# Regrouping the TensorE stages of a windowed channel-attention layer by tile form, with another beginning

### What is the reference?

```python
xn  = group_norm(x, 32 groups)
qkv = conv1x1(xn, w_qkv) + b_qkv                    # 64 -> 192 channels
qkv = depthwise_conv3x3(qkv, w_dw, pad 1) + b_dw
# per window n and head h, channels c, d in 16, pixels x, y in 64
q, k, v = windows(qkv)
attn = softmax(einsum('nhcx,nhdx->nhcd', q, k) * temperature, axis=d)
o    = einsum('nhcd,nhdx->nhcx', attn, v)
gate = gelu(einsum('nhcx,yx->nhcy', v, w_mlp) + b_mlp)
out  = x + conv1x1(unwindow(o * gate), w_proj) + b_proj
```

### What does the change do?

- The steps' order on TensorE: the scores are followed at once by the first gates where a step has any; the mix units are issued as two and then six in a row; the second gates stand ahead of the application of the probabilities, which is followed by the next scores. Depthwise units are cut as 0 and 3, or 2 and 1.
- Mix units 3 and 11 of a chunk go to `pair_ps`, the banks of the transpose and projection, and VectorE empties them.
- The scores of a step a = 2 no longer wait for the last `gate_biased`; the next masking on VectorE waits for `gate_done`. The bank of a score matmul is `h ^ b` instead of `h`.
- The beginning: `dw` is built in 8 units of 8 products from four row tiles of 32 rows (each with its copy of the taps, `hot` spread over 128 partitions) into four banks, emptied with 1536 elements a partition at a time; the square-root table is loaded and the edges of T padded earlier; `normalise` of the first chunk is done in halves; its mix units use four PSUM buffers instead of two; the load of the edges moves behind the x bands on SyncE's queue.

```diff
 NEG = -3.0e38
 TAP_ROWS = 32
-PX = 4
+PX = 2
+TILES = P // TAP_ROWS
+BUILDS = HW // (PX * TILES)
 
 
 def units():
 
-    order = [("build", n) for n in range(HW // PX)] + [("mean", 0), ("var", 0)]
-    order += [("mix", 0, g) for g in range(COLS)] + [("dw", 0, v) for v in range(3 * HALF // SPLIT)]
+    order = [("mean", 0), ("var", 0)]
+    order += [("dw", 0, v) for v in range(3 * HALF // SPLIT)]
     for i in range(STEPS):
-        order += fillers(i)
+        order += [unit for unit in fillers(i) if not aside(unit)]
     return {name: at for at, name in enumerate(order)}
+
+
+def aside(unit):
+
+    return unit[0] == "mix" and unit[2] % 8 == 3
 
...
-        hot_b = z[0:TAP_ROWS].rearrange("p c w -> p (c w)")[:, 0:HW * K].rearrange("p (x k) -> p x k", k=K)
+        hot_b = patches[:].rearrange("p b w k -> p (b w k)")[:, 0:BUILDS * PX * K].rearrange("p (x k) -> p x k", k=K)
         loaded = qkv[:].rearrange("p a k w c -> p (a k w c)").rearrange("p (r w) -> p r w", w=W)
         first = [loaded[:, n * BAND:(n + 1) * BAND] for n in range(6)] + [staged[:, n] for n in range(2)]
 
-        work = [psum("work0", [P, 2, 512]), psum("work1", [P, 2, 512])]
-        pair_ps = psum("pair_ps", [P, 2, 512])
+        unit_ps = psum("unit_ps", [P, 4, 512])
+        rest_ps = psum("rest_ps", [P, 4, 512])
+        banks = [unit_ps, rest_ps]
+        work = [unit_ps[:, 0:2], unit_ps[:, 2:4]]
+        quarter = [half[:, 2 * m:2 * m + 2] for half in banks for m in range(2)]
+        pair_ps = rest_ps[:, 0:2]
         turn_ps, proj_ps = pair_ps[:, 0], pair_ps[:, 1]
-        score_ps = psum("score_ps", [P, 2, 512])
+        score_ps = rest_ps[:, 2:4]
         gate_ps = score_ps[:, :, BATCH * C:]
...
+        def evacuate_first(engine, copy, g):
+
+            engine.wait_ge(first_full[g % 4], g // 4 + 1)
+            copy(z[0:NPATCH, :, 4 * g:4 * g + 4].rearrange("p c (b t) -> p c b t", t=2),
+                 quarter[g % 4][0:NPATCH, :, 0:2 * QKV].rearrange("p t (b c) -> p c b t", b=2)
+                 ).then_inc(first_free[g % 4], 1)
+
...
+        def evacuate_aside(engine, copy, n, g):
+
+            engine.wait_ge(aside_full, (n - 1) * 2 + g // 8 + 1)
+            copy(z[0:NPATCH, :, 4 * g:4 * g + 4].rearrange("p c (b t) -> p c b t", t=2),
+                 pair_ps[0:NPATCH, :, 0:2 * QKV].rearrange("p t (b c) -> p c b t", b=2)).then_inc(aside_free, 1)
 
...
                 sp.dma_start(first[n], halves[0, :, n * BAND:(n + 1) * BAND, :]).then_inc(x_in[n], 16)
+            sp.wait_ge(x_in[BANDS - 1], 16)
+            sp.dma_start(z[NPATCH:K].rearrange("p c w -> p (c w)"), edges[0]).then_inc(edges_in, 16)
             prefill(0)
             prefill(1)
             load_t(1)
...
-            act.dma_start(tap_w[0:TAP_ROWS], taps).then_inc(taps_in, 16)
-            act.dma_start(hot_b, hot).then_inc(taps_in, 16)
+            act.dma_start(tap_w[:], taps).then_inc(taps_in, 16)
+            act.dma_start(hot_b, hot).then_inc(hot_in, 16)
             act.dma_start(consts[:], weights).then_inc(consts_in, 16)
-            act.dma_start(z[NPATCH:K].rearrange("p c w -> p (c w)"), edges[0]).then_inc(edges_in, 16)
...
+            def evacuate_build(m):
+
+                act.wait_ge(built, m + 1)
+                px = PX * TILES
+                copy(dw[0:K, :, m * px:(m + 1) * px].rearrange("p c (r x) -> p c r x", x=PX),
+                     banks[m % 2][0:K, :, 0:PX * QKV].rearrange("p r (x c) -> p c r x", x=PX)).then_inc(dw_ready, 1)
 
...
-            for n in range(HW // PX):
-                evacuate_build(n)
+            for m in range(BUILDS):
+                evacuate_build(m)
+            act.wait_ge(zeroed, 1)
+            nc.scalar.activation(small[:, 6:7], zeros[:, 0:1], ACT.Sqrt)
             act.wait_ge(x_in[0], 16)
             act.wait_ge(x_in[1], 16)
             copy(T[:, 1:, 1:1 + W], loaded[:, 0:BAND + 1]).then_inc(first_copied, 1)
             deviation(0)
-            act.wait_ge(zeroed, 1)
             for g in range(0, COLS, 2):
-                evacuate_mix(act, copy, 0, g)
+                evacuate_first(act, copy, g)
             for v in range(0, 6, 2):
                 evacuate_dw(act, copy, 0, v)
             tables = 0
...
-                if a == 2:
+                if a >= 2:
                     v_up(i)
                     exponent(i)
                     if more:
-                        evacuate_dw(act, copy, n, 0)
-                if a == 3:
-                    exponent(i)
-                    if more:
-                        evacuate_dw(act, copy, n, 3)
-                    v_up(i)
+                        evacuate_dw(act, copy, n, 3 * a - 6)
                 if (n, a) == (BANDS - 1, 2):
                     deviation(1)
                 now = gelus_in(i)
...
                 dve.wait_ge(scores_done, i + 1)
+                if i % 2 or i == 0:
+                    dve.wait_ge(gate_done, min(i + 2, STEPS) if i else 1)
                 if i:
                     dve.wait_ge(probs_t_ready, i)
                 over = [P, 2, BATCH, C]
...
             variance(0)
             normaliser(0)
-            pads(0)
-            normalise(0, 0)
-            normalise(0, 1)
+            for at in (0, COLS // 2):
+                for b in range(2):
+                    normalise(0, b, at, COLS // 2)
             for g in range(1, COLS, 2):
-                evacuate_mix(dve, copy, 0, g)
+                evacuate_first(dve, copy, g)
             pads(1)
             normalise(1, 0)
             normalise(1, 1)
...
+                if a == 2:
+                    gate_up(i + 1)
+                if a < 2 and i:
                     residual(i - 1)
                 divide(i)
                 turn(i)
-                if now:
-                    if i:
-                        residual(i - 1)
+                if a >= 2:
+                    residual(i - 1)
+                if n < CHUNKS and a < 2:
+                    evacuate_aside(dve, copy, n, 8 * a + 3)
+                if now and (a == 3 or i == 0):
                     gate_up(now[1])
                 if n < CHUNKS and a == 2:
                     evacuate_dw(dve, copy, n, 1)
...
+            def build_dw(m):
+
+                if m > 1:
+                    pe.wait_ge(dw_ready, m - 1)
+                for x in range(PX):
+                    for r in range(TILES):
+                        rows = slice(r * TAP_ROWS, (r + 1) * TAP_ROWS)
+                        last = nc.tensor.matmul(banks[m % 2][0:K, r, x * QKV:(x + 1) * QKV],
+                                                hot_b[rows, m * PX + x, :], tap_w[rows, 0], start=True, stop=True)
+                last.then_inc(built, 1)
 
...
+            def mix_aside(i, n, g):
+
+                pe.wait_ge(v_t_ready, i + 1)
+                if i:
+                    pe.wait_ge(out_ready, i)
+                mix_group(pair_ps, g).then_inc(aside_full, 1)
+
+            def mix_first(g):
+
+                if g >= 4:
+                    pe.wait_ge(first_free[g % 4], g // 4)
+                if g == 0:
+                    pe.wait_ge(half_ready, 1)
+                    wait_free(pe, ("mean", 0))
+                    wait_free(pe, ("var", 0))
+                if g == COLS // 2:
+                    pe.wait_ge(patches_ready, 1)
+                mix_group(quarter[g % 4], g).then_inc(first_full[g % 4], 1)
 
...
-                    pe.wait_ge(gate_biased, max(j for m in range(i) for j in gates_in(m)) + 1)
+                    pe.wait_ge(gate_biased, max(j for m in range(i) for j in gates_in(m)) + 1 - (i % BATCHES == 2))
                 for g in range(BATCH):
                     q, k = windows(i, g)[:, 0], windows(i, g)[:, 1]
                     for b in range(2):
                         pair = slice(b * C, (b + 1) * C)
                         for h in range(2):
                             rows = slice(h * HW, (h + 1) * HW)
-                            last = nc.tensor.matmul(score_ps[pair, h, g * C:(g + 1) * C], q[rows, pair], k[rows, pair],
+                            last = nc.tensor.matmul(score_ps[pair, h ^ b, g * C:(g + 1) * C], q[rows, pair], k[rows, pair],
                                                     start=True, stop=True)
                 last.then_inc(scores_done, 1)
 
...
             def gates(j, i):
 
-                pe.wait_ge(masked, i + 1)
+                if j == gates_in(i)[1]:
+                    pe.wait_ge(masked, i + 1)
                 if j:
                     pe.wait_ge(gate_biased, j)
                 if j // BATCHES > i // BATCHES:
...
                     pe.wait_ge(out_ready, i)
+                if i % BATCHES < 2 and i // BATCHES + 1 < CHUNKS:
+                    pe.wait_ge(aside_free, i // BATCHES * 2 + i % BATCHES + 1)
                 for g in range(BATCH):
                     for h in range(2):
                         at = slice((2 * g + h) * HW, (2 * g + h + 1) * HW)
                         for b in range(2):
                             rows = slice(b * C, (b + 1) * C)
```

(102 more changed lines are left out.)

### Where does the old version spend its time?

One profiled execution on the slowest core, in us unless ns is written; L12 is line 12 of the kernel. 1 busy time (PEld: TensorE's weight loads), 2 busy tenths in 40 slices (PEclk: granted clock), 3 DMA queues, 4 the chain that ended last, 5 costly groups with the idle time before them and its releaser, 6 DMA issues.

```text
span 712.7 us, 32309 instructions
## 1 busy us (share of the span) xinstructions
PE 652.1 (91%) x14984; PEld 571.6 (80%) x14984; DVE 511.4 (72%) x788; ACT 494.7 (69%) x637; POOL 0.3 (0%) x5
## 2 busy tenths in 40 slices
PE   3995879999999999997999999999999999999964
PEld 2994768888888989796888979798988888888943
DVE  3533458878887988875686868776768778686785
ACT  1554277868787777777597877778787778687822
POOL 0000000000000000000000000000000000000000
PEclk9999999999999999999899999999999999999985
DMA  9833061443516061607126170505041313213022
GB/s 263 296 136 96 3 114 34 145 133 92 186 51 228 19 231 48 198 5 133 69 31 177 21 185 5 186 4 186 5 139 52 127 62 88 99 21 120 4 76 45
DMA packets 28772, 73.24 MB, mean 103 GB/s; under 512 B 9719, under 2 KB 16247, under 8 KB 23575
## 3 DMA queue, kind: packets, MB, share of 16 engines
q1 hardware_dynamic: 28380, 69.31, 33.3%
q10 hardware_dynamic: 258, 1.87, 1.3%
HBM read 54.40 MB, written 16.78 MB: 100 GB/s over the span
## 4 chain that ended last, share of the span: by engine, by line
PE 87%; ACT 4%; DVE 4%; issue 2%; DMA 1%; ACTq 0%; DVEq 0%
PE work L639 26%; PE work L619 25%; PE pair_ps L726 9%; PE work L590 6%; PE pair_ps L717 6%; PE score_ps L677 5%; PE score_ps L693 5%; PE pair_ps L703 4%; ACT z L290 2%; DMA z<-in_hot 1%; DVE z L380 1%; ACT scores L306 0%; DVE scores L495 0%; DVE total L491 0%; DVE probs_t L502 0%
## 5 line engine op out<-in xcount | busy, mean ns | idle before, releaser
L290 ACT ACTIVATE z<-work 100x768 f32<-100x768 f32 x248 | 188.1, 808 | 71.9 <-PE work L619 71.9
L619 PE MATMUL work<-consts,patches 64*100 64x192 f32 x2048 | 203.1, 339 | 13.2 <-DVE patches L447 6.5
L639 PE MATMUL work<-z,dw 109*64 109x64 f32 x6144 | 192.9, 223 | 1.3 <-DVE z L380 1.3
L639 PEld LDWEIGHTS work<-z,dw 109*64 109x64 f32 x6144 | 184.4, 138 | 8.7 <-issue 6.6
L619 PEld LDWEIGHTS work<-consts,patches 64*100 64x100 f32 x2048 | 159.2, 165 | 33.1 <-issue 11.5
L290 ACT ACTIVATE qkv<-work 128x1024 f32<-128x1024 f32 x78 | 79.1, 1014 | 30.2 <-PE work L639 30.1
L470 DVE TENSOR_TENSOR scores<-score_ps,consts 128x512 f32<-128x512 f32 x64 | 44.1, 689 | 52.8 <-PE score_ps L677 52.7
L462 DVE TENSOR_TENSOR gate<-pair_ps,gate 128x512 f32<-128x512 f32 x64 | 44.1, 689 | 47.4 <-PE pair_ps L717 45.4
L726 PE MATMUL pair_ps<-gate,consts 128*128 128x256 f32 x256 | 75.9, 421 | 1.0 <-DVE gate L462 1.0
L312 ACT ACTIVATE v_t<-pair_ps 128x512 f32<-128x512 f32 x64 | 38.2, 597 | 42.8 <-PE pair_ps L703 41.0
L306 ACT ACTIVATE scores<-scores 128x512 f32<-128x512 f32 x64 | 40.4, 632 | 31.0 <-DVE scores L477 29.3
(11 more groups left out here) (45 smaller groups left out, 572.9 us busy)
## 6 DMA issues: line engine op xcount, KB each, us to landing
staged<-in_x SPq DMA_DIRECT2D x18, 1024.0 KB, 4.8
out_y<-staged SPq DMA_DIRECT2D x15, 1024.0 KB, 5.7
T<-in_x SPq DMA_DIRECT2D x12, 1152.0 KB, 7.5
seen<-in_x SPq DMA_DIRECT2D x32, 256.0 KB, 3.3
qkv<-in_x SPq DMA_DIRECT2D x6, 1024.0 KB, 24.6
T<-in_x SPq DMA_DIRECT2D x3, 1088.0 KB, 6.4
z<-in_edges SPq DMA_DIRECT2D x5, 288.0 KB
out_y<-staged SPq DMA_DIRECT2D x4, 256.0 KB, 3.0
```

The source lines that it names most:

```text
L290: return nc.scalar.activation(to, of, ACT.Copy)
L619: last = nc.tensor.matmul(to[0:NPATCH, t, b * QKV:(b + 1) * QKV], patches[image, b, g], w1[image], start=True, stop=True)
L639: last = nc.tensor.matmul(to[h * HW:(h + 1) * HW, m // 8, m % 8 * NW:(m % 8 + 1) * NW], dw[0:K, c, :], z[0:K, c, :], start=True, stop=True)
```

### How long did it take before?

| | |
|---|---|
| time, median of 3 (lowest, highest) | 717.61 us (716.95, 725.25) |
| the profiled execution: its time, its span | 714.53 us, 712.7 us |
| busy share of the span | PE 91%, PEld 80%, DVE 72%, ACT 69% |
| mean granted TensorE clock | 0.979 |
| chain that ended last, by engine | PE 87%, ACT 4%, DVE 4%, issue 2%, DMA 1% |
| L639 PE matmul `work<-z,dw` (dw units), x6144 | 192.9 us busy |
| L619 PE matmul `work<-consts,patches` (mix units), x2048 | 203.1 us busy, 13.2 us idle before |
| L290 ACT `z<-work` (empties a mix unit), x248 | 188.1 us busy, 808 ns each |
| L380 DVE `z<-work` (the same, first chunk; timeline) | 0.96 us each |

### What did the forecast say?

The prediction took a serial chain behind TensorE's build of dw to bound the beginning and TensorE itself the steady state. From 717.6 us it took 19 us and 15 us, giving 683.6, predicted as 684 us, range 668 to 697 us.

### Faster or slower?

The edit saved 3.6% of the run time.

The changed kernel takes 693.36 us (median of 4, 692.72 to 696.52) against 718.37 us (median of 4; the table ahead has the first three): ratio 0.9642, 95% interval 0.9583 to 0.9700. Timed once more on another chip it took 692.28 us against 714.99 us, ratio 0.9675 (0.9622 to 0.9728). The profiled execution took 696.52 us.

A forecast was written before the change was run, and what follows sets the result against it.

The forecast's parts named there:

- the term of the beginning: Before the first scores: mix begins 16 us earlier and its stage takes 3 us less, together 19 us gained.
- that of the steady state: Chunks after the beginning: fewer changes of form on TensorE save 1.0 us a chunk over 15 chunks, 15 us.
- the first mix unit: In the beginning: mix begins near 46 us instead of 61.99 us, 16 us gained.
- the first chunk's mix stage: In the beginning: 18.5 us with two buffers becomes some 15 us with four, 3 us gained.
- the step that left the aggregate of the group-norm statistics at 40.27 us: In the beginning: whole first pair's statistics set the start, aggregate at 40.27 us plus 1.02 us.
- ScalarE's copies of the build: In the build of dw: 16 times about 1.4 us, 22 us from about 14, ending near 37 us.
- The price of a change of form: TensorE's steady state: some 0.2 us each, from mix runs of 0.90 us for one unit and 1.55 for two.
- the step that carried the fewer changes of form over to the mix units: Steady state: about nine fewer changes give 1.5 us a chunk, 1.0 kept because six units run at ScalarE's 0.81 us pace.
- The feared way to slower: Steady state: probabilities 2 us later in each of 30 steps, 60 us, about 758 us; slower by over 2%: 0.02.

### Why the prediction of 684 us held, and where its terms were wrong

The change gives 25.0 us (718.37 to 693.36) on one chip and 22.7 us on another, where 34 were forecast, inside the range of 668 to 697 us. The main cause is the new beginning. With it alone, and the steady state as before, the kernel took 692.48 us, beside 692.28 us for the full change and 714.99 for the kernel before on the same chip. That the total held was in part luck: the term of the beginning was 10.8 us too small and that of the steady state some 15 us too large, and the last chunk and the stands of TensorE in chunks 6 to 8, which had no term, gave back some of the gain.

- **The beginning was priced at 19 us and brought 29.8** (first scores at 63.56 instead of 93.36 us): the first mix unit came 25.4 us earlier where 16 were forecast, and the first chunk's mix stage got 4.4 us shorter where 3 were. What was right: the build of `dw` was the limit, the statistics take its place, some 5 us pass from the aggregate's end to the first mix unit (4.7 measured), and the first chunk's mix stage takes 15 us with four buffers (14.2 measured, 18.5 before). The forecast had no term for TensorE's clock there. It was granted at half (0.50) from 25 to 40 us, and the first four units took 4.94 us where four later ones took 2.60. What failed is the step that left the aggregate of the group-norm statistics at 40.27 us: it came at 30.82. The arrival of the x bands had been taken as given, though the change also moves the load of the edges, nine long rows, behind them. With that load alone put back in the changed kernel, the aggregate came at 38.91 us and the kernel took 701.4 us. With it alone moved in the kernel before, the aggregate came at 31.37 us and nothing was won (717.38 us beside 714.63), as the build still ended at 53 us. The four buffers and the normalising in halves were not timed apart.
- **ScalarE's copies of the build were priced by their elements** at the pace of before, 22 us for all, so that the build would end near 37 us. They took 11.6 us, and it ended at 24.3. The change also turned the order in which a copy walks its elements, and with the old order put back a copy of the same 1536 elements took 2.80 us instead of 1.45 and the kernel 698.24 us. With the statistics at 41 us this error would have cost nothing; with them at 31.8 us the faster walk was worth 4.5 us of the beginning.
- **The regrouping was priced at 15 us, 1.0 us a chunk, and brought nothing that can be measured:** 0.8 us in the first of two traces and -0.3 in the second, over eleven undisturbed chunks. A group of 64 x 64 tiles behind another does save 0.11 to 0.15 us. The price of a change of form, some 0.2 us, was read in part from a single mix unit of 0.90 us in the first chunk, where the form does not change, but it is near the truth: in the first chunk of the changed kernel two units take 1.30 us from start to start, and between groups of another form they take 1.48 us. Nine changes at that price are 1.6 to 1.8 us a chunk, not 1.5. But the step that carried the fewer changes of form over to the mix units failed: six in a row took 4.74 us where three pairs had taken 4.44. At 0.65 us a unit and one change of form they would have taken some 4.1, an estimate, but TensorE waits for ScalarE, which needs 0.81 us to empty a buffer. The forecast named that pace and took too little off for it, 0.5 us of 1.5. It also missed a wait: the mix pair that stood between the application and the next scores had covered VectorE's product, and without it the step after is 8.76 us instead of 8.39.
- **The last chunk was left out of the sum** and cost 3.6 to 4.5 us (36.5 to 41.0 or 40.1). It has no units to fill TensorE, so VectorE's residual, moved behind the division and the transpose, came onto the path: the application of the probabilities waited 4.36 us for it in two steps. With VectorE's and ScalarE's old order in that chunk alone it took 38.4 us. The remaining 2 to 3 us stay open between TensorE's order and its lower clock.
- **The feared way to slower, ScalarE and VectorE delaying the probabilities by 2 us a step, did not come:** the mix unit in the projection's banks relieves ScalarE. Without it the kernel took 704.86 us, 12.6 us more.
- **Of the 29.8 us, 2.7 to 7.6 were given back in chunks 6 to 8,** and 6.0 to 7.3 with the beginning alone, by stands of TensorE of 2.7 to 4.4 us inside a group of matmuls, most of them followed by a stretch at half the clock. The forecast had no term for them. The traces show that a 16 KB packet of the instruction queue ends 1.23 to 1.51 us before each of 30 such stands is over, and that all lie in chunks whose start reloads rows of the edges ahead of x. Whether that packet gets through just ahead of the burst differs from trace to trace: the kernel before had it at 370.15 us, ahead of the burst of chunk 7, and no stand there; the beginning alone had it at 350.25 us, near the end of the burst, and stood 4.42 us. So the likely cause is that TensorE's program comes late behind these transfers, but no run moved the reloads, and that the new beginning as such makes the stands more frequent is not shown.

### What carries over to other kernels?

When a change makes a stage cheaper, look for what arrives next, and whether the same change moves that too: of two limits at 53 and 41 us, the second set the start at once when the first fell, and taking down the second alone won nothing. Before putting like matmuls in a row, compare the unit's cost on TensorE with the time in which its buffer is emptied, and see which short wait of another engine the old interleaving covered. An order tuned for steps with filler work should be looked at again in the last steps, which have none. When an engine stands with no semaphore to wait for, look at the instruction queue and at the transfers ahead of its next packet.

### What did the runs show of the hardware?

- ScalarE's copy from PSUM of 1536 elements a partition took 1.45 us or 2.80 us, by the order of its walk alone: 8 neighbouring floats written in turn, or steps of 256 bytes.
- Nine long rows (432 KB) queued behind the constants cut DMA from 425 to 248 GB/s in the stretch from 10 to 20 us and made the statistics of 8 MB of x 8.1 to 8.9 us later. Six such rows (288 KB) ahead of x and y went with 52 GB/s from 341 to 347 us.
- Changing the form of tiles costs 0.11 to 0.15 us here. The Trainium skill, page "TensorEngine Tiling (Array Packing)", section "Key Properties", states that a change of tiling mode drains TensorE. The 0.47 us of scores right behind an application, against 0.62 us behind mix units, agree in direction.
- TensorE stood up to 4.42 us between two matmuls of one group with no semaphore to wait for. It stood from 348.35 to 352.77 us, and the mean granted clock of the stretch from 350 to 355 us was 0.55, nearly all of it at 1.2 GHz instead of 2.4, with a DMA share of 0.77. Each of 30 such stands in ten traces ended 1.23 to 1.51 us after a 16 KB packet of the instruction queue, which had come 11.0 to 13.8 us after the one before instead of the usual 4.4.
